# A decoder layer in fp32r on one core: the instruction queues of all engines reordered, and part of the transposed probabilities copied by VectorE

## The edit

The diff changes the order of the queues of all engines, and where some work is done:

- In the opening four PSUM banks instead of two take the products, VectorE mixes the first operand, loads are issued in another order, and steps of sequence 0 move to other product numbers. Eight search rounds of sequence 1 leave it.
- The search rounds of the next sequence are spread otherwise: three before each group, one instead of two between the maxima and the normalisation of a head, the others after a head.
- In heads 1 and 2 of a group VectorE copies the first bank of transposed probabilities, between the rotations of the next head's queries and keys.
- The output projection of a group is cut into three parts, one of them behind the last head's weighing of values.
- The hidden values of the experts are split by ScalarE (high) and GpSimd (low), and the out-product takes three of their four chunks for all tiles, then the last. One scaling per adjacency is folded into another.
- The closing LayerNorm of a sequence moves from before the next sequence's attention to behind its first head.

```diff
-EXPS_AT = (12, 18, 24, 30)
-SPLITS_AT = {29: (0,), 30: (1,), 32: (2,), 33: (3,), 44: (4,), 45: (5,)}
+EXPS_AT = (12, 19, 26, 33)
+SPLITS_AT = {29: (0,), 30: (1,), 32: (2,), 34: (3,), 44: (4,), 45: (5,)}
+MIXER_OUT_AT, ADJACENCY_AT = 39, 42
+
+
+def rounds(b, g):
+
+    if b + 1 == B:
+        return 0, (0,) * GH, (0,) * GH
+    if b == 0:
+        return 3, (1, 1, 1, 1), (2 if g == 0 else 5, 3, 3, 2)
+    return 3, (1, 1, 1, 1), (0 if g == 0 else 4, 2, 2, 1)
+
+
+def product_bank(j):
+
+    return (4, 5, 0, 1)[j % 4] if j < 32 else 4 + j % 2
...
-        fo = sx
+        fo = xn
...
-            sp.dma_start(vec[:, :], dram["vec"]).then_inc(s_vec, 16)
-            sp.dma_start(wqk, dram["wqkT"]).then_inc(s_vec, 16)
+            sp.dma_start(wqk, dram["wqkT"]).then_inc(s_wqk, 16)
             sp.dma_start(cT[:, 0, :], dram["cT"][0]).then_inc(s_cT[0], 16)
             sp.dma_start(xT[0], dram["xT"][0]).then_inc(s_xT[0], 16)
+            sp.dma_start(W[1], dram["W"][1]).then_inc(s_W[1], 16)
+            sp.dma_start(cT[:, 1:B, :], dram["cT"][1:B].rearrange("b p t -> p b t")).then_inc(s_cT[1], 16)
+            sp.dma_start(W[2], dram["W"][2]).then_inc(s_W[2], 16)
...
-                    sp.wait_ge(s_sh2, 12 * (k - 1))
+                    sp.wait_ge(s_sh2, 12 * (k - 1) - 4)
+                    sp.wait_ge(s_mix0, 4)
...
-                if j in (9, 15, 21, 27):
-                    load_chain((9, 15, 21, 27).index(j))
+                if j in (9, 16, 23, 30):
+                    load_chain((9, 16, 23, 30).index(j))
...
-                if j == 32:
-                    load_tail(0)
...
+                if j == 37:
+                    load_tail(0)
+                if j == 42:
...
+                    load_set(b, g, 0)
+                    if b > 0 and g == 1:
+                        store_out(b - 1)
...
+            def hidden_lo(b, e):
+                for i in range(C):
+                    pool.wait_ge(s_hh, 16 * b + 4 * e + i + 1)
+                    tt(ol[:, i, :], of[:, i % 2, :], oh[:, i, :], ALU.subtract).then_inc(s_hs, 1)
...
+                    if b > 0 and g == 0:
+                        root(("out", b - 1))
...
+                for e in range(E):
+                    hidden_lo(b, e)
+                    if b == 0 and e < 2:
+                        weight_lo(20 + 2 * e)
+                    if more and e < 3:
+                        root((("x1", "x2", "xn")[e], b + 1))
+                    if b == 0 and e < 2:
+                        weight_lo(21 + 2 * e)
+            root(("out", B - 1))
...
-            for m in range(3):
-                act.dma_start(W[m], dram["W"][m]).then_inc(s_W[m], 16)
-            act.wait_ge(s_vec, 32)
+            act.dma_start(vec[:, :], dram["vec"]).then_inc(s_vec, 16)
+            act.dma_start(W[0], dram["W"][0]).then_inc(s_W[0], 16)
...
-                    nc.scalar.copy(stage[:, j % 4, :], ps[:, SA + j % 2, :]).then_inc(s_kev, 1)
+                    nc.scalar.copy(stage[:, j % 4, :], ps[:, product_bank(j), :]).then_inc(s_kev, 1)
...
-                act.wait_ge(s_T, 3 * n + 1)
-                nc.scalar.copy(PT[0], ps[:, SA, :]).then_inc(s_PT, 1)
+                if n % GH not in (1, 2):
+                    act.wait_ge(s_T, 3 * n + 1)
+                    nc.scalar.copy(PT[0], ps[:, SA, :]).then_inc(s_PT0, 1)
...
-                if j == 34:
+                if j == 39:
...
+                        act.drain()
+                        nc.scalar.copy(oh[:, i, :], of[:, i % 2, :]).then_inc(s_hh, 1)
...
-            def split_hidden(b, e, k=None, rounds=(0, 0, 0, 0)):
-                for i in range(C):
-                    dve.wait_ge(s_gel, 16 * b + 4 * e + i + 5)
-                    v.tensor_copy(oh[:, i, :], of[:, i % 2, :])
-                    v.drain()
-                    v.tensor_tensor(ol[:, i, :], of[:, i % 2, :], oh[:, i, :], ALU.subtract).then_inc(s_hs, 1)
-                    search(k, rounds[i])
-
-            def layer_norm(key, src, dst, done=None):
+            def moments(src):
...
-                    v.tensor_scalar(tx[:, t, :], tx[:, t, :], 1.0, None, ALU.add)
+                    v.tensor_scalar(tx[:, t, :], tx[:, t, :], 1.0, gam[:, 0:1], ALU.add, ALU.mult)
...
-                    v.tensor_scalar(tx[:, t, :], tx[:, t, :], gam[:, 0:1], None, ALU.mult)
...
+            dve.wait_ge(s_xT[0], 16)
+            for c in range(C):
+                v.tensor_scalar(x2[:, c, :], xT[0][:, c, 1:T + 1], vec[:, COL["mix"] + c:COL["mix"] + c + 1], None,
+                                ALU.mult)
+                v.drain()
+                v.scalar_tensor_tensor(mk[0][:, c, :], xT[0][:, c, 0:T], omm[:, c:c + 1], x2[:, c, :], ALU.mult,
+                                       ALU.add).then_inc(s_mix0, 1)
...
-            search(1, 8)
...
-            for i in range(4):
-                dve.wait_ge(s_kst[i], 16 * PRODUCTS // 4)
-            with_bias()
             for b in range(B):
                 more = b + 1 < B
                 k = b + 1
-                START, BEFORE, AFTER = (2, (2, 2, 2, 2), (2, 2, 2, 2) if b == 0 else (2, 0, 0, 2)) if more else (
-                    0, (0,) * 4, (0,) * 4)
                 for g in range(NG):
                     G = b * NG + g
+                    START, BEFORE, AFTER = rounds(b, g)
                     search(k, START)
-                    for hh in range(2):
-                        rotate(G, g, hh, 0)
-                        rotate(G, g, hh, 1)
+                    rotate(G, g, 0, 0)
+                    rotate(G, g, 0, 1)
                     if more:
                         exponents(4 * k + g)
+                    rotate(G, g, 1, 0)
+                    rotate(G, g, 1, 1)
                     for hh in range(GH):
                         n = 4 * G + hh
                         maxima(n)
@@ -930,12 +957,24 @@
                         normalise(n)
                         if 1 <= hh < 3:
                             rotate(G, g, hh + 1, 0)
+                            dve.wait_ge(s_T, 3 * n + 1)
+                            v.tensor_copy(PT[0], ps[:, SA, :]).then_inc(s_PT0, 1)
                             rotate(G, g, hh + 1, 1)
-                        search(k, AFTER[hh])
+                        if hh == g == 0 and b > 0:
+                            moments(h)
                         if more and hh == 0:
                             sums(4 * k + g)
-                        if more and hh == 2:
+                        if hh == g == 0:
+                            if b > 0:
+                                normed_to(("out", b - 1), h, fo).then_inc(s_fin, 1)
+                                v.drain()
+                            else:
+                                for i in range(4):
+                                    dve.wait_ge(s_kst[i], 16 * PRODUCTS // 4)
+                            with_bias()
+                        if more and hh == 3:
                             gated(4 * k + g)
+                        search(k, AFTER[hh])
...
-                if more:
-                    threshold(k)
...
-                def add_expert(e, k=None, rounds=(0, 0, 0, 0)):
+                def add_expert(e):
                     for t in range(TC):
                         v.drain()
                         dve.wait_ge(s_y, 20 * b + 4 * e + t + 9)
                         v.scalar_tensor_tensor(h[:, t, :], ps[:, SA + t, :], lg[:, 5, t, e:e + 1], h[:, t, :],
                                                ALU.mult, ALU.add).then_inc(s_ye, 1)
-                        search(k, rounds[t])
-
-                fill = b + 2 < B
-                in_out, in_split = ((1, 1, 1, 1), (1, 1, 0, 0)) if fill else ((0,) * 4, (0,) * 4)
-                if more:
-                    adjacency(k)
+
                 for t in range(TC):
                     dve.wait_ge(s_y, 20 * b + t + 5)
                     v.tensor_tensor(h[:, t, :], ps[:, SA + t, :], h[:, t, :], ALU.add).then_inc(s_ye, 1)
-                split_hidden(b, 0, b + 2, in_split)
                 if more:
+                    search(k, SEARCHES - searched[k])
+                    threshold(k)
+                    adjacency(k)
                     layer_norm(("x1", k), x1, x1)
+                add_expert(0)
+                if b + 2 < B:
+                    search(b + 2, 4)
+                if more:
                     symmetric(k)
-                add_expert(0, b + 2, in_out)
-                split_hidden(b, 1, b + 2, in_split)
+                add_expert(1)
                 if more:
                     layer_norm(("x2", k), x2, x2, s_x2)
-                add_expert(1, b + 2, in_out)
-                split_hidden(b, 2, b + 2, in_split)
-                if more:
                     layer_norm(("xn", k), x2, xn, s_xn)
-                add_expert(2, b + 2, in_out)
-                split_hidden(b, 3, b + 2, in_split)
+                if b + 2 < B:
+                    search(b + 2, 4)
+                add_expert(2)
+                if b + 2 < B:
```

(115 more changed lines are left out.)

40 lines of the change are left out of this document (12 added, 28 removed).

## What the kernel has to compute

```python
# mixer: k, v, r from x mixed with its shifted copy, then a scan over time
k = key @ Wk; v = value @ Wv; r = sigmoid(rec @ Wr)
...
x = ln(x + (r * wkv(k, v)) @ Wo)
# adjacency from the context
sim = einsum('bhnd,bhmd->bnm', Q, K) / (sqrt(d) * H)
threshold = top_k(sim, 153)[0][:, :, -1:]
A = sigmoid(sim) * (sim >= threshold)
A = (A + A.T) * 0.5
x = ln(x + (1 - gamma) * x + gamma * A)
# attention and experts
h = x + attention(ln(x, w1, b1))                 # rotary embedding, causal
y = h + moe(ln(h, w2, b2))                       # top 2 of 4 experts, gelu(x @ we1 + be1) @ we2 + be2
out = ln(x + y)
```

## The kernel as it stood

| what | value |
|---|---|
| time, median of 3 (range) | 2135.33 us (2134.05 to 2137.12) |
| profiled execution: its own time / its span | 2134.51 us / 2132.3 us |
| busy PE / PEld / DVE | 1829.9 us (86%) / 1307.4 us (61%) / 1509.6 us (71%) |
| busy ACT / POOL | 822.2 us (39%) / 593.4 us (28%) |
| mean granted TensorE clock | 0.948 of full speed |
| L73 MAX8, L75 MATCH_REPLACE8, on DVE | x320 each, mean 690 ns and 676 ns |
| L453 on POOL, one low half of a head (128x512) | mean 1280 ns |

### Profiler output for the unedited kernel

The page is one execution under the profiler, slowest core; times in us unless marked ns, Lnnn a source line. Parts: engine busy times, 40 slices in busy tenths (PEclk is TensorE's granted clock), DMA queues, the critical chain, the costliest instruction groups (busy, mean ns, idle before and its releaser), DMA issues.

```text
span 2132.3 us, 21860 instructions
## 1 busy us (share of the span) xinstructions
PE 1829.9 (86%) x7392; PEld 1307.4 (61%) x7392; DVE 1509.6 (71%) x2815; ACT 822.2 (39%) x1622; POOL 593.4 (28%) x409
## 2 busy tenths in 40 slices
PE   5977877878887698999998889999988989999787
PEld 2433455665654476767765667776756767767565
DVE  4888868879786988787786889778866543434433
ACT  4654244545352214355441125544521153444210
POOL 2545235545452312333230013323400021212000
PEclk9998999999989799999998999999998999999999
DMA  5334445333426452332352443233243422332340
GB/s 199 133 109 157 158 169 192 119 133 119 179 99 250 149 221 100 134 133 79 140 214 77 168 162 134 79 134 145 102 164 135 183 104 111 119 118 79 119 156 21
DMA packets 36951, 293.01 MB, mean 137 GB/s; under 512 B 4452, under 2 KB 4836, under 8 KB 19944
## 3 DMA queue, kind: packets, MB, share of 16 engines
q1 hardware_dynamic: 35832, 284.29, 35.9%
q10 hardware_dynamic: 1008, 7.34, 0.8%
HBM read 217.16 MB, written 74.45 MB: 137 GB/s over the span
## 4 chain that ended last, share of the span: by engine, by line
PE 39%; issue 8%; DVE 8%; ACT 5%; DVEq 5%; POOL 1%; ACTq 0%; POOLq 0%
PE ps L1084 8%; PE ps L1085 8%; PE ps L1086 8%; PE ps L1125 5%; PE ps L1157 4%; DVE qk L777 2%; DVEq L76 1%; PE ps L1076 1%; PE ps L1221 1%; DVEq L74 1%; DVE PrPT L791 1%; DVE nmax L783 1%; DVEq L775 1%; DVE m L73 1%; ACT PrPT L610 1%
## 5 line engine op out<-in xcount | busy, mean ns | idle before, releaser
L1084 PE MATMUL ps<-xh,w 128*128 128x512 f32 x768 | 303.4, 395 | 5.6 <-ACT rc L704 2.7
L1085 PE MATMUL ps<-xl,w 128*128 128x512 f32 x768 | 299.3, 390 | 0.0
L1086 PE MATMUL ps<-xh,w 128*128 128x512 f32 x768 | 299.1, 389 | 0.0
L439 POOL TENSOR_TENSOR sh<-sh,rope 128x512 f32<-128x512 f32 x128 | 170.0, 1329 | 301.1 <-ACT sh L602 301.0
L73 DVE MAX8 m<-tk 128x8 f32<-128x512 f32 x320 | 220.8, 690 | 31.0 <-ACT simst L557 18.1
L1084 PE MATMUL ps<-w,oh 128*128 128x512 f32 x448 | 183.2, 409 | 45.2 <-issue 45.1
L75 DVE MATCH_REPLACE8 tk<-m,tk 128x512 f32<-128x512 f32 x320 | 216.4, 676 | 0.9 <-issue 0.9
L1125 PE MATMUL ps<-qk 128*128 128x128 f32 (+3 forms) x512 | 181.2, 475 | 31.4 <-DVE qk L777 30.8
L610 ACT ACTIVATE PrPT<-ps,nmax 128x128 f32<-128x128 f32 (+3 forms) x256 | 132.2, 525 | 165.8 <-DVE nmax L783 165.1
L1157 PE MATMUL ps<-PrPT,Vg 128*128 128x512 f32 (+3 forms) x512 | 165.6, 469 | 26.9 <-ACT PrPT L614 23.0
L601 ACT ACTIVATE sh<-ps,vec 64x512 f32<-64x512 f32 x128 | 87.7, 685 | 250.3 <-PE ps L1086 186.0
(11 more groups left out here) (163 smaller groups left out, 3563.1 us busy)
## 6 DMA issues: line engine op xcount, KB each, us to landing
w<-w_scratch SPq DMA_DIRECT2D x72, 2048.0 KB, 8.1
w_scratch<-w SPq DMA_DIRECT2D x24, 2048.0 KB, 10.1
ws<-in_wset SPq DMA_DIRECT2D x48, 512.0 KB, 4.7
kvr_scratch<-h SPq DMA_DIRECT2D x48, 256.0 KB, 2.1
wkv<-kvr_scratch SPq DMA_DIRECT2D x16, 768.0 KB, 6.4
qk<-in_W SPq DMA_DIRECT2D x4, 1024.0 KB, 11.3
sim_scratch<-simst SPq DMA_DIRECT2D x4, 1024.0 KB, 4.7
wkv<-in_x SPq DMA_DIRECT2D x4, 1024.0 KB, 7.3
```

The lines of the kernel that those rows point to most:

```text
L439: tt(sh[:, a, :], sh[:, a, :], rope[:, 1, :], ALU.mult).then_inc(s_rs, 1)
L1084: mm(dst, ah, bh, start=start, stop=False, skip_group_check=True)
L1085: mm(dst, ah, bl, start=False, stop=False, skip_group_check=True)
L1086: ins = mm(dst, al, bh, start=False, stop=stop, skip_group_check=True)
```

## A guess before measuring

The prediction took TensorE, busy for 86% of the span, to bound the kernel. Its savings summed to 102 us; with 10 us added for new waits, the net was 92 us, so 2043 us, range 1990 to 2095 us.

## Measured

Change in run time: -3.3%.

The kernel after the change takes 2067.26 us (median of 4 runs, 2061.89 to 2068.51), against 2136.22 us for the kernel before beside it. The ratio is 0.9672, 95% interval 0.9651 to 0.9693: 69 us faster.

What follows compares the result with a forecast made beforehand.

Steps and rivals of the forecast that it cites:

- Four banks give 8 us, eight rounds fewer 5 us: Opening: four banks take 8 of 17.4 us of waits; eight search rounds fewer before its end take 5 us more.
- The experts' product no longer waits for the whole split: 20 us: Experts: the out-product no longer waits for a whole split, which takes off 20 of 46.7 us.
- the wait for GpSimd's low halves: Experts: GpSimd's 1.28 us per chunk delays them, part of the strongest way to end slower.
- The projection behind the last head: 20 us: Attention: the output projection's part behind the last head fills the wait for its copy, 20 of 24.5 us.
- The closing LayerNorm leaves the start of the sequences, where the scores waited up to 9.3 us: 12 us: Start of three sequences: without the closing LayerNorm, the scores' waits for the rotation lose 12 of 30.8 us.
- One round fewer before each normalisation takes 25 us off the waits for probabilities: Attention: one search round fewer before each normalisation takes 25 of 66.1 us of waits, nearly all in sequence 0.
- VectorE gets more to do in attention, which leaves little slack: 10 us back: Attention: some 18 us more VectorE work on 244 makes new waits for rotations, 10 us added over three sequences.
- the way to end slower: VectorE becomes the limit, groups of three sequences lengthen, searches move the wait, experts are delayed: about 2150 us; slower 0.05.
- VectorE's copy of the first bank takes 12 us off: Attention: VectorE's copy starts during ScalarE's next second half, about 0.6 us in 32 heads; 12 of 23.0 us off.
- fewer gaps would raise the clock of 0.90 in sequence 0: Sequence 0: fewer gaps may raise the clock of 0.90, a few us, already within the range.

## Looking back

### Why the prediction's direction was right and several of its sizes were wrong

The forecast was 2043 us in a range of 1990 to 2095; the kernel takes 2067 us, 69 us less than before where 92 were forecast. The direction and the reason for it, that TensorE bounds the kernel and its waits can be taken away, held. Of the terms of the sum, some were far off, and in both directions. By place, the forecast took 13 us off the opening, 32 us off the stages of gate and experts with the starts behind them, and 47 us off attention, 10 of new waits allowed for. Measured are 41.6 and 38.0 us off the first two, and attention became 13.6 us longer. That the total came out within 24 us of the forecast is in good part luck: two errors of some 35 and 60 us in opposite directions.

**The main cause of the gain is the order of the work in two places outside attention.** The opening, up to the first scores of sequence 0, fell by 41.6 us (255.2 instead of 296.8 us), and the four stretches of gate and experts by 38.0 us; runs show the cause for the first alone. In the opening the largest part is where the steps of sequence 0 stand among the 48 products: with them at their old product numbers, and all else of the change kept, the first scores came at 282.6 us, 27.4 us later, and the kernel took 2085 us, 18 us more (the profiled execution was 10 us above that median). The new start (loads, and the first operand mixed by VectorE) is worth 9.6 us of the opening, the eight search rounds taken out of it 11.4 us; neither of these two moved the whole kernel's time beyond the spread. The three add up to 48.4 us, more than the 41.6: each was measured by itself, so what they share is counted twice, and single executions differ.

**"Four banks give 8 us, eight rounds fewer 5 us": too small, and the wrong part.** The eight rounds were worth 11.4 us of the opening, as said. With two PSUM banks again the opening took 256.4 us, 1.2 us more, and TensorE waited 7.9 us for ScalarE to copy products out, where the kernel before, also with two banks, had 17.4 us. So most of what the forecast read as a shortage of banks went with the order of ScalarE's queue: in the kernel before, TensorE waited 5.25 us for a copy while ScalarE did the sixteen multiplications for the mixer's operands that stood ahead of it, from 26.8 to 37.4 us. The Trainium skill, "Perfetto Trace Analysis", section "Matmuls", advises to rotate independent groups through different banks so that evacuation overlaps the next group; here two banks were already nearly enough once ScalarE's queue was in another order. The step that was left out of the sum is the place of the products. Products that don't depend on VectorE belong ahead of the point where TensorE must wait for it; in the kernel before, 13 of the 48 stood behind the mixer's output product of sequence 0, in the kernel after 8. The Trainium skill, "Perfetto Trace Analysis", section "Optimization Strategy", says that a kernel whose regimes have different busiest engines may gain from interleaving them. The 27.4 us of the opening show that the place in the interleaving counts, too.

**"The experts' product no longer waits for the whole split: 20 us": right direction, too small, and the mechanism not isolated.** The waits ahead of the products for which the profile names no other engine, 46.7 us over the kernel, are gone, and the wait for GpSimd's low halves, feared in the forecast, is 2.4 us in total. The stages of gate and experts lost 38.0 us, 10.9 of which are the starts of sequences, below; that leaves 27. This rests on the two traces; no run separated the product's new order from the split's move to ScalarE and GpSimd.

**"The projection behind the last head: 20 us": right in its wait.** The wait for the last head's copy went from 24.5 to 1.3 us, and the groups of sequence 3, which prepare no next sequence, fell from 73.3 to 70.1 us; 1.3 of these 3.2 us are VectorE's copy, below. But TensorE now comes sooner to the mixer's product of the next sequence, and waits there 13.1 us in total for a load (3.5 to 4.8 us, three times), where it waited for none before.

**"The closing LayerNorm leaves the start of the sequences, where the scores waited up to 9.3 us: 12 us": right there, but paid back behind the first head.** The wait of 9.3 us stood at the first scores of sequence 0, where no LayerNorm closes a sequence. At the starts of sequences 1 to 3 the scores waited 7.4, 7.4 and 3.2 us for their rotations; now they wait 3.1, 4.0 and nothing, 10.9 us less. In its new place the LayerNorm stands ahead of the maxima of head 1, and TensorE waits for the probabilities of that head 5.0 us in sequence 1 and as long in sequence 2, where each of these waits was 1.25 us before. VectorE at that place in sequence 1, the LayerNorm's last step, the sum with the bias and the maxima:

```profile
793.06 2.87 DVE L784 TENSOR_SCALAR xn<-h,mv,rstd 128x512 f32<-128x512 f32 x4 [0.83 <-POOL rstd L446]
796.02 2.50 DVE L890 TENSOR_TENSOR h<-x,bo 128x512 f32<-128x512 f32 x4
798.43 1.68 DVE L811 TENSOR_REDUCE nmax<-ps 128x1 f32<-128x128 f32 x4
```

These two waits are as long in the run with head 0's search rounds put ahead of the scans. No run put the LayerNorm back alone.

**"One round fewer before each normalisation takes 25 us off the waits for probabilities": wrong.** They were 66.1 us before and are 67.8 us now. In the last three groups of sequence 0 they did fall, from 39.5 to 15.1 us, but the wait for ScalarE's copy of the transposes grew from 7.4 to 26.2 us: one wait turned into the other, because ScalarE's queue had not become shorter. In head 0 of the second group TensorE waited 3.48 us for the probabilities and 2.13 us for the copy before, 0.76 and 4.82 us after, 5.6 us both times; ScalarE was busy up to the copy without a gap, with exponentials and splits of weights. In head 3 of that group 7.0 us of waiting became 3.9 us, and there ScalarE itself idles for the load of weights that it splits ahead of the copy:

```profile
413.62 1.05 ACT L623 CAST w<-ws 128x1024 fp32r<-128x1024 f32 x1 [3.35 <-DMA ws<-in_wset]
417.62 1.04 ACT L623 CAST w<-ws 128x1024 fp32r<-128x1024 f32 x1 [2.94 <-DMA ws<-in_wset]
418.57 0.58 ACT L646 COPY PrPT<-ps 128x512 f32<-128x512 f32 x1
```

Over the three groups these waits for loads are 18.8 us, where they were 1.5 us before. In sequences 1 and 2 a new wait of 5 to 6 us arose in every group: in the first of each it stands behind the LayerNorm, as said; in the six others it comes from the place of head 0's search rounds, as the next paragraph shows.

**"VectorE gets more to do in attention, which leaves little slack: 10 us back": three times too small, and the reason was mainly not the load.** The attention of sequences 1 and 2 became 29.7 us longer. The free search rounds of head 0 had moved behind the two scans of the mixer, whose operands ScalarE and GpSimd deliver later: VectorE idled 4.0 us there, then did the rounds, and came late to the maxima of head 1, for which TensorE waited. With only those rounds put back ahead of the scans, the same number of rounds and the same copies, such a group fell from 78.8 to about 73 us and the kernel from 2067 to 2013.69 us (ratio to the kernel before 0.9436, 0.9412 to 0.9459). So the change hid 54 us of its own gain by one line in the wrong place, 49 of them in attention. What the forecast named as the way to end slower came true in part: the groups of sequences 1 and 2 did lengthen, and searches did move a wait. The forecast read VectorE's busy share, 83% and some 89% with the added work, and not the order of its queue.

**"VectorE's copy of the first bank takes 12 us off": wrong in sum.** With that copy alone given back to ScalarE the kernel took 2050.09 us, 17 us less (0.9608, 0.9584 to 0.9631). Where VectorE has time, in sequence 3, the copy shortens a group by 1.3 us as forecast; in sequences 1 and 2 it makes no difference as long as head 0's rounds stand behind the scans; in sequence 0, where ScalarE and GpSimd also split the weights, it costs 18 us. Of 16.0 us over three groups there, 10.1 us are the same matmuls at a mean granted clock of 0.90 instead of 0.95 of 2.4 GHz. The Trainium skill, "TensorE: Matmul & The Clock Gate", section "What's actually happening", says that the throttled clock is the default and activity releases it. In sequence 1 the runs agree: three groups with 22.3 us of idle time on TensorE ran at 0.96, and with 11.7 us at 1.00. In sequence 0 the sum of the idle time doesn't decide: with the copy back on ScalarE it was 40.9 us at 0.95, and with head 0's rounds ahead of the scans 39.7 us at 0.91:

```profile
331.80:599.30 267.50, 227.83 (x937) 169.67 (x936) 232.15 (x390) 128.64 (x255) 136.06 (x78) 0.91 0.41 152
```

Why the waits grow there, and which of them bring the clock down, was not settled. The forecast held it possible that fewer gaps would raise the clock of 0.90 in sequence 0; over its last three groups it was 0.90 before and after.

### What to carry to other kernels

In a queue that runs in order, independent filler work belongs ahead of an operation that waits for another engine, not behind it: two to five search rounds on the wrong side of two scans cost 49 us over ten groups of attention, and the kernel 54 us. On the bounding engine, work that depends on nothing should be done before the first point where it must wait for a slower chain; a chain's filler that hides behind it before a reorder can be exposed after it: put back, the eight rounds made the opening 11.4 us longer. Moving an operation to a busy engine has a price that differs by stage, so work it out by stage: here the copy brought 5 us in one sequence, nothing in two, and cost 18 us in one. And a wait that has gone may stand behind the next one: taking search rounds off the way to the probabilities mostly exposed ScalarE's queue in sequence 0.

### What the runs showed of the hardware

A wait can cost more than its own length, when the granted clock falls with it. The weighing of the values of one head takes 2.40 us at the full clock; in sequence 0 of the kernel after, behind a wait of 4.82 us, it took 4.61 us:

```profile
367.84 4.61 PE L1197 MATMUL ps<-PrPT,Vg 128*128 128x512 f32 x8 [4.82 <-ACT PrPT L646]
...
977.78 2.40 PE L1197 MATMUL ps<-PrPT,Vg 128*128 128x512 f32 x8 [0.45 <-DVE PrPT L961]
```

The busy times of these two stretches, the one of sequence 1 first (stretch, length, busy time of PE, PEld, DVE, ACT and POOL, then the granted clock, the DMA share and GB/s):

```profile
977.80:980.20 2.40, 2.40 (x11) 1.60 (x11) 1.79 (x3) 0.80 (x3) 1.21 (x1) 1.00 0.82 314
367.80:372.40 4.60, 4.56 (x9) 2.77 (x10) 4.38 (x7) 0.71 (x3) 4.60 (x3) 0.50 0.00 0
```

The clock is 1.00 and 0.50: of the two levels, 2.4 GHz and 1.2 GHz, the second for the same eight matmuls behind the long wait. It is also part of why the rounds moved ahead of the scans gave 5.6 us per group in sequence 1, where VectorE had idled 4.0 us: the mean granted clock of the three groups rose from 0.96 to 1.00, and TensorE's busy time for the same matmuls fell from 213.8 to 207.5 us, 2.1 us per group; its idle time fell by 3.5 us per group.

An operation on VectorE or GpSimd can take longer beside one on the other. In group 2 of sequence 1, GpSimd's product of two 128x512 operands (L456) took 2.17 us beside VectorE's first scan, and VectorE's second scan 2.28 us beside GpSimd's next product; with head 0's search rounds ahead of the scans, the same product took 1.28 us beside these rounds, and the same scan, with GpSimd idle for most of it, 1.20 us.
